# Windows of finished sums stored by SyncE, with ScalarE waiting for the accumulators, in a graph attention kernel

### What does this kernel compute?

```python
# one block: x + GAT(xn) + linear-attention mix(xn), then a mixture of 16 experts; 3125 nodes, 256 features,
# 50000 edges sorted by dst, 8 heads
xn = layernorm(x)
h = einsum('nf,hfd->hnd', xn, W); a_s, a_d = <h, att_src>, <h, att_dst>
e = leaky_relu(a_s[:, src] + a_d[:, dst], 0.2)
for each head:                      # edges plus one self loop per node
    m = segment_max(e, dst); ex = exp(e - m[dst])
    out = segment_sum(h[src] * ex / den[dst], dst)
    agg += softmax(gate)[head] * out
```

### What was edited?

- `agg_rows`, one slab for each step, becomes `agg_win`, one slab for each window. SyncE goes through the 196 windows, four at a time, reads from a table at which step each ends and in which of 16 slots its sum stands, waits for `acced` to reach it, and stores 128 KB. Each store waits for the second but last one.
- VectorE, which waited for the stores themselves before it wrote a half of `acc` anew, waits for `acc_free`. ScalarE raises it in two new stages, `release(0)` and `release(1)`, after waiting until the number of stores has reached a value that it loads from `step_tab`.
- The loads of flags, the stores of the maxima and of the mixed rows, and the last loads of the maxima move from SyncE to ScalarE's queue.
- Two new small parts on VectorE in the first stage work out the tables; a matmul and three instructions that made `last_row` go.
- In combine a plain load by SyncE takes the place of GpSimd's indirect gather of AG.

```diff
-        agg_rows = dram("agg_rows", (GROUPS * G, P, D))
-        cst = sb("cst", [P, 4 * P + 16 + SJ + 2 * NT + 1 + HG * H + 2 * E + 2 * P + G + 4])
-        ident, tri, ones, same_win = (cst[:, i * P:(i + 1) * P] for i in range(4))
-        o = 4 * P
+        agg_win = dram("agg_win", (NP // DW, P, D))
...
+                        pool.wait_ge(steps_in, 1)
+                        pool.dma_start(win_last.rearrange("j p -> p j"), last_step[:, :].bitcast(I32)).then_inc(s_chunk_row, 16)
+                    pool.wait_ge(s_chunk_row, 48)
                     pool.dma_start(chunk_row[:, :, :], step_chunk.rearrange("(o i) n -> o i n", o=1)).then_inc(s_chunk_row, 16)
+                    pool.dma_start(win_end[:, :], win_last.rearrange("(o j) p -> o (j p)", o=1)[:, 0:WINDOWS]).then_inc(s_chunk_row, 16)
...
-                    for j in range(2):
-                        line.do(dve.tensor_scalar(by_tile[:, j, :], tile_win[:, j, :], cnt[:, j:j + 1], None, ALU.mult))
                     dve.sem_inc(steps_in, 1)
-                    dve.wait_ge(steps_ps, 1)
-                    line.do(dve.tensor_scalar(last_row[:, :], pE[:, 448:448 + NT], float(DW), dst_no, ALU.mult, ALU.add))
...
+                    def window_ends():
+                        dve.wait_ge(s_chunk_row, 80)
+                        line.do(dve.tensor_scalar(win_slot[:, :], win_end[:, :], 2 * HG - 1, None, ALU.bitwise_and))
+                        line.do(dve.tensor_scalar(win_end[:, :], win_end[:, :], 1.0, None, ALU.add))
+
+                    def windows_done():
+                        by_step = chunk_row[:, 0, :].rearrange("o (q s j) -> o j q s", s=G, j=SJ)
+                        for j in range(SJ):
+                            for i in range(2):
+                                line.do(dve.tensor_scalar(places[:, i, j * P // G:(j + 1) * P // G], by_step[:, j, :, i * HG], -1.0, float(HG * i), ALU.mult, ALU.add))
+                        line.do(dve.tensor_tensor(halves[:, 1, :, :], places[:, :, :], group_start.unsqueeze(1).to_broadcast([1, 2, SP_ // G]), ALU.add))
+                        line.do(dve.tensor_scalar(halves[:, 0, :, :], halves[:, 1, :, :], 1.0, None, ALU.add))
+                        line.do(dve.tensor_scalar(halves[:, :, :, :], halves[:, :, :, :], 1, None, ALU.arith_shift_right))
+                        for i in range(2):
+                            line.do(dve.tensor_scalar(step_tab[:, :, G + 1 + 2 * i:G + 3 + 2 * i].rearrange("o g c -> o c g"), halves[:, :, i, :], 16.0, 16.0, ALU.mult, ALU.add))
...
-                                dve.wait_ge(s_agg[k % VA], turns_of(k))
+                                dve.wait_ge(acc_free, k - VA + 1)
...
+                    def release(i):
+                        def stage(g):
+                            if g == 0:
+                                return
+                            at = step_tab[0:1, g - 1, G + 3:G + 5] if i == 0 else step_tab[0:1, g, G + 1:G + 3]
+                            stored = nc.values_load_multi_w_load_instructions(at, engines=(mybir.EngineType.Activation,), min_val=16, max_val=16 * (WINDOWS + 1))[1]
+                            for c in range(2):
+                                act.wait_ge(s_agg[c], stored[c])
+                            act.sem_inc(acc_free, 1)
+                        return stage
+
+                    def load_flags(g):
+                        wait(act, stat, g - V2, TOP)
+                        act.dma_start(flg[:, g % V2, :], flag_rows[g * G * H:(g + 1) * G * H, :]).then_inc(s_flg[g % V2], 16)
+
+                    @node_tile
+                    def store_x2(t):
+                        wait(act, mixed, t)
+                        act.dma_start(row(mix_rows, t), hx[:, t % 2, :]).then_inc(s_x2[t % 2], 16)
+
+                    def store_top(g):
+                        wait(act, td_in, g)
+                        if g:
+                            act.wait_ge(s_top, 16 * g)
+                        by_half = top_rows.rearrange("(t s) w -> t (s w)", s=HG)[2 * g:2 * g + 2, 0:P * MW]
+                        act.dma_start(by_half.rearrange("i (p c) -> p i c", c=MW), topd[:, g % V2, :, :]).then_inc(s_top, 16)
+                    tops = top_rows[:, 0:DW * MW].rearrange("n (d c) -> n d c", c=MW)[:, :, 0:H + 1]
+
+                    def load_tops(g):
+                        if g == GROUPS - 1:
+                            act.wait_ge(s_top, 16 * GROUPS)
+                            for j in range(SJ):
+                                n = min(P, GROUPS * G - j * P)
+                                act.dma_start(ml[0:n, j, :, :], tops[j * P:j * P + n, :, :]).then_inc(s_top, 16)
...
-                    groups([(1, fifth), (1, last_flags), (1, last_max), (3, keep_den(1)), (1, mean_square), (1, copy_h), (0, copy_as), (1, shrink), (1, exps), (0, copy_eq),
-                            (2, keep_den(0)), (1, copy_top), (0, copy_on)])
+                    groups([(0, load_flags), (2, release(0)), (1, fifth), (1, last_flags), (1, last_max), (3, keep_den(1)), (2, store_top), (1, mean_square), (1, copy_h), (0, copy_as),
+                            (2, release(1)), (1, shrink), (1, exps), (1, store_x2), (0, copy_eq), (2, keep_den(0)), (1, copy_top), (0, copy_on), (2, load_tops)])
...
+                    for c in range(2):
+                        sp.sem_inc(s_agg[c], 16)
...
-                    def store(i):
-                        def stage(g):
-                            k = 2 * g + i
-                            for q in range(PARTS):
-                                wait(sp, acced, g, i * HG + (q + 1) * HP)
-                                sp.dma_start(agg_rows[k * HG + q * HP:k * HG + (q + 1) * HP, :, :].rearrange("s p f -> p s f"),
-                                             acc[:, k % VA, q * HP:(q + 1) * HP, 0:D]).then_inc(s_agg[k % VA], 16)
...
-                    groups([(0, load_flags), (2, load_tops), (1, store_x2), (2, store(0)), (1, store_top), (2, store(1))])
+                    sums = acc[:, :, :, :].rearrange("p v s f -> p (v s) f")
+                    for w in range(WINDOWS - 4, -1, -4):
+                        ends = nc.values_load_multi_w_load_instructions(win_end[0:1, w:w + 4], engines=(mybir.EngineType.SP,), min_val=1, max_val=STEPS)[1]
+                        slots = nc.values_load_multi_w_load_instructions(win_slot[0:1, w:w + 4], engines=(mybir.EngineType.SP,), min_val=0, max_val=2 * HG - 1)[1]
+                        for i in range(3, -1, -1):
+                            n = WINDOWS - 1 - w - i
+                            sp.wait_ge(s_agg[n % 2], 16 * (n // 2 + 1))
+                            sp.wait_ge(acced.sem, ends[i])
+                            sp.sem_inc(s_gate, 1)
+                            sp.dma_start(agg_win[w + i, :, :], sums[:, ds(slots[i], 1), 0:D].rearrange("p c f -> p (c f)")).then_inc(s_agg[n % 2], 16)
...
+                    def load_sums(t, c, r):
+                        if isinstance(t, int) and t < 2:
+                            return
+                        sums_to(t, c)
+
+                    def sums_to(t, c):
+                        wait(sp, agg_in, t - 2)
+                        m = (WINDOWS * DW - (NT - 1) * P) if isinstance(t, int) and t == NT - 1 else P
+                        rows_of = row(agg_win.rearrange("w (d h) f -> (w d) (h f)", h=H), t)
+                        sp.dma_start(AG[0:m, c, :, :].rearrange("p h f -> p (h f)"), rows_of[0:m, :] if m < P else rows_of).then_inc(s_AG[c], 16)
...
+                    sums_to(0, 0)
                     for k in range(KD):
                         sp.dma_start(W[:, k, :, :], a["W"][:, k * P:(k + 1) * P, :].rearrange("h p d -> p h d")).then_inc(consts.sem, 16)
+                    sums_to(1, 1)
...
-                    pipeline(sp, NT, [(0, load_x), (7, store)])
+                    pipeline(sp, NT, [(0, load_sums), (0, load_x), (7, store)], extra=3)
...
-
-                    def gather(t, c, r):
-                        wait(pool, agg_in, t - 2)
-                        pool.sem_inc(s_gate, 1)
-                        pool.tensor_copy(lr[:, c:c + 1], col(last_row, t)).then_inc(lr_in.sem, 1)
-                        wait(pool, lr_in, t)
-                        pool.sem_inc(s_gate, 1)
-                        pool.indirect_dma_start(AG[:, c, :, :].rearrange("p h f -> p (h f)"), None,
-                                                agg_rows.rearrange("s (d h) f -> (s d) (h f)", h=H), at_row(lr[:, c:c + 1])).then_inc(s_AG[c], 16)
...
-                    pipeline(pool, NT, [(0, gather), (2, with_x), (3, with_bias), (6, with_beta), (8, scatter)])
+                    pipeline(pool, NT, [(2, with_x), (3, with_bias), (6, with_beta), (8, scatter)])
```

More of the change, by code:

```diff
@@ L43 @@
 HP = HG // PARTS
-TAB = 20
+TAB = 21
 BIG = 1e30
@@ L181, in build @@
         xs_rows, ys_rows = dram("xs_rows", (E * PART + 2 * P, D)), dram("ys_rows", (SLOTS, D))
-        agg_rows = dram("agg_rows", (GROUPS * G, P, D))
```

(65 more changed lines are left out.)

### What does the profiler show before the change?

The page is one execution under the profiler, slowest core; times in us unless marked ns, Lnnn a source line. Parts: engine busy times, 40 slices in busy tenths (PEclk is TensorE's granted clock), DMA queues, the critical chain, the costliest instruction groups (busy, mean ns, idle before and its releaser), DMA issues. The chain is left out here.

```text
span 1556.8 us, 30254 instructions
## 1 busy us (share of the span) xinstructions
PE 1181.1 (76%) x6192; PEld 956.0 (61%) x6193; DVE 998.2 (64%) x2854; ACT 497.6 (32%) x1969; POOL 707.7 (45%) x782
## 2 busy tenths in 40 slices
PE   5995566989888887766675399999992699999600
PEld 4664344666666665544453388888881699999500
DVE  6565345878877776755666468999965244444367
ACT  2552221333232232222221455565531122323200
POOL 1002666556666566666610256767663011111363
PEclk9997577999999999978988699999995799999855
DMA  5143565777777777766656843343413972222254
GB/s 186 45 92 100 111 186 169 235 228 237 236 225 232 222 223 217 220 191 205 207 161 158 258 137 117 134 148 129 143 62 101 343 257 71 71 70 71 67 163 142
DMA packets 219210, 255.68 MB, mean 164 GB/s; under 512 B 57205, under 2 KB 193016, under 8 KB 215640
## 3 DMA queue, kind: packets, MB, share of 16 engines
q1 hardware_dynamic: 177464, 140.79, 28.6%
q0 software_dynamic: 30992, 103.79, 22.6%
q10 hardware_dynamic: 10640, 9.86, 2.1%
HBM read 139.69 MB, written 114.67 MB: 163 GB/s over the span
## 5 line engine op out<-in xcount | busy, mean ns | idle before, releaser
L740 POOL DMA_INDIRECT rows<-node_rows,srcT x391 | 404.7, 1035 | 236.5 <-issue 117.8
L1053 PE MATMUL pO<-rows,pw 128*128 x1184 | 348.5, 422 | 56.8 <-DVE acc L836 37.3
L836 DVE SCALAR_TENSOR_TENSOR acc<-acc,rsc,pO 128x257 f32<-128x257 f32 x592 | 281.8, 476 | 114.2 <-PE pO L1053 53.8
L1053 PEld LDWEIGHTS pO<-rows,pw 128*128 128x128 f32 x1184 | 220.7, 206 | 115.3 <-issue 89.5
L1413 PE MATMUL pW_<-W_again,aT 128*128 128x256 f32 x800 | 181.6, 380 | 0.9 <-DVE res L1481 0.8
L1413 PEld LDWEIGHTS pW_<-W_again,aT 128*128 128x128 f32 x800 | 148.5, 191 | 20.0 <-DVE res L1481 1.7
L1859 POOL DMA_DIRECT2D ys_rows<-ye x64 | 34.7, 542 | 236.7 <-DVE ye L1810 232.7
L1775 PEld LDWEIGHTS pHe<-xeT,w1e 128*128 128x128 f32 x1024 | 127.5, 196 | 12.7 <-DVE w1e L1800 9.5
L1775 PE MATMUL pHe<-xeT,w1e 128*128 128x128 f32 x1024 | 128.3, 280 | 8.8 <-DVE xeT L1793 8.8
L1749 ACT ACTIVATE hT<-pHe,b 128x128 f32<-128x128 f32 x256 | 73.2, 368 | 191.4 <-PE pHe L1775 188.8
L1784 PE MATMUL pYe<-w,hT 128*128 x512 | 122.5, 383 | 1.0 <-issue 0.9
(11 more groups left out here) (332 smaller groups left out, 1941.9 us busy)
## 6 DMA issues: line engine op xcount, KB each, us to landing
agg_rows<-acc SPq DMA_DIRECT2D x296, 256.0 KB
w<-in_ffn_w SPq DMA_DIRECT2D x32, 512.0 KB, 5.7
xe<-xs_rows ACTq DMA_DIRECT2D x64, 128.0 KB, 2.0
ys_rows<-ye POOLq DMA_DIRECT2D x64, 128.0 KB, 2.0
rows<-node_rows,srcT POOLq DMA_INDIRECT x391
node_rows<-xna SPq DMA_DIRECT2D x25, 136.0 KB
xna<-in_x SPq DMA_DIRECT2D x5, 640.0 KB, 11.8
mix_rows<-hx SPq DMA_DIRECT2D x25, 128.0 KB
```

The lines of the kernel that those rows point to most:

```text
L740: pool.indirect_dma_start(rows[:, k % RING, :], None, node_rows[:, :], at_row(srcT[:, k:k + 1])).then_inc(s_rows[k % len(s_rows)], 16)
L836: dve.scalar_tensor_tensor(out=acc[:, k % VA, s % HG, 0:D + 1], in0=before, scalar=rsc[:, g % V2, s:s + 1], in1=pO[n % PB][:, 0:D + 1], op ...
L1053: pe.matmul(pO[n % PB][:, 0:D + 1], pw[:, s // HG, s % HG, :], rows[:, ds(at[s % 4], 1), 0:D + 1].rearrange("p c f -> p (c f)"), start=Tru ...
```

### What were the times without the change?

| | before |
|---|---|
| median of 3 runs | 1474.23 us (1471.39 to 1474.81) |
| span of the profiled execution | 1556.8 us |
| TensorE, VectorE, ScalarE, GpSimd busy | 76%, 64%, 32%, 45% |
| DMA | 255.68 MB, mean 164 GB/s |
| stores `agg_rows<-acc` | 296 of 256.0 KB, 187.6 to 843.0 us |
| gathers `rows<-node_rows` | 391, mean 1035 ns of GpSimd each |
| gathers `AG<-agg_rows` | 25, median 5.8 us from issue to landing |

### What did the forecast say?

Edge stage bound by TensorE and VectorE chained in program order, late groups by the ring of gathered rows. Sum -12 + 17 + 5 - 7 = +3, plus about +3 for register loads: 1480 us, range 1447 to 1505.

### What happened to the run time?

Run time went up by 5.6%.

| | before | after |
|---|---|---|
| median | 1473.34 us (1471.39 to 1474.81, 4 runs) | 1553.95 us (1549.31 to 1559.73, 4 runs) |
| ratio | | 1.0556, 95% interval 1.0526 to 1.0587 |
| span of the profiled execution | 1556.8 us | 1558.0 us |
| DMA moved | 255.68 MB | 203.29 MB |

The change made the kernel 81 us slower. The two spans look alike only because the profiled execution of before was a slow one (1556.8 us, against runs of 1471 to 1475): its groups in the edge stage took 14 to 30 us each. After the change it runs from 182.6 to 861.6 us, 679.0 us. That is +99.7 us of a difference of 96.2 us in span, so the whole loss lies there, and 94 us of it in the first 21 groups (411 us against 317).

The account below looks back on a forecast made before the run.

Parts of the forecast that it names:

- the cost of loading registers: Loading registers on ScalarE: about +3 us, added after the other terms' sum of +3.
- ScalarE's waits for the stores and its issues: First 21 edge groups: store waits delay scaling and exponential, 21 x (0.5 to 1.2) us; with three moved issues 10 to 25.
- The new register loads: Loading registers on ScalarE: about +3 us on top of the other terms.
- the three moved issues: Three issues per group moved to ScalarE, counted together with its store waits in 10 to 25 us.
- Gathers that land sooner: Edge stage, nearly all after 600 us: 5 to 20 us back, entered in the sum as -12.
- The maxima fetched later: End of edge stage: ScalarE fetches the maxima from 836 instead of 831 us and VectorE waits, +5 us.
- Small transfers no longer behind two gathers, and GpSimd's sum sooner: Start of combine: GpSimd's sum, waited for 4.28 us, comes sooner; small transfers no longer behind AG's gathers; -7 us in all.

Follow-up runs that it names:

- second trace of before: The kernel before, unchanged, run again for a trace whose span is that of the timed runs: 1463.56 us (one run), span 1461.8 us.
- shifted kernel: The kernel before with 80-byte table rows, the whole table beginning one word (4 bytes) later: 1632.32 us (one run) against 1472.41.

### Why was the prediction wrong?

The forecast was 1480 us with a range of 1447 to 1505, even between faster and slower; 1553.95 us were measured.

**The step that failed: the cost of loading registers.** The sum had about 3 us for it, for the new loads alone. The main cause of the measured outcome is that the change made the old loads slow. It widened the rows of the per-group table from 20 to 21 words (`TAB`), so that three rows in four no longer start on a multiple of 16 bytes. ScalarE's load of 16 values went from a median of 1.02 us to 3.7, and each of TensorE's four loads of four values in a group from 0.33 to 1.0 us. With the slots put in rows of 64 bytes and all else as changed, the kernel took 1474.61 us instead of 1553.95: 75 to 79 of the 81 us are this one constant. Put into the old kernel alone, it cost 122 us. An estimate of ScalarE's share is 27 slow loads x 2.7 us = 73 us, all in series, because the copies, the release and the scaling factors that VectorE waits for stand behind that load in ScalarE's order. How much of the loss TensorE's loads carry was not separated. Among the first 21 groups, those with a slow load took 20.5 us on average and those with a fast one 16.7, which is 3.8 us for a load of ScalarE's that is 2.7 us longer.

The rest of the sum is judged where this cause is out of the way, by the changed kernel with the table cut in two. It was 5.4 us above its own before, where +6 was forecast. The parts below are read from one trace of each kernel, and those two spans are 13.7 us apart (1475.5 and 1461.8).

- **ScalarE's waits for the stores and its issues, forecast at 10 to 25 us: the place was about right, the mechanism was not.** The first 21 groups took 16.5 us in the median instead of 15.0, 30 us in all (347 - 317). The prediction had ScalarE wait at the top of a group for a window that ends in step 15 of the group just done, until its sum had landed. ScalarE never waited for a store: in all 72 releases, in this trace and in that of the change, the release followed 0.53 to 0.54 us after the load of its two counts had ended. The release at the top asks for the counts at the middle of the group before, 8 steps earlier than assumed. The release in the middle stood behind the slots and the 16 copies, and VectorE waited 52.2 us for it, in 27 groups, each time ahead of the ninth sum. With that release moved ahead of them the kernel took 1460.12 us, and about half of the 30 us was gone (333 - 317 is left).
- **The new register loads, forecast at 3 us: probably too little.** From the start of its load to the release, each release took 1.03 us of ScalarE in the median. In either order of release and copies this stands ahead of the scaling factors. With the release first, VectorE took these up 11.0 us after the first sum of a group, where it was 10.2 before. That is the size of what is left in each group, 15.8 us against 15.0. It was not tried by itself, nor were the three moved issues, for which the forecast had nothing left: 21 x (0.5 to 1.2) us alone is 10.5 to 25.2.
- **Gathers that land sooner, forecast at 5 to 20 us back: right.** The last 15 distances between groups came to 234 us instead of 250. From 620 to 740 us before, ScalarE waited 49.1 us for gathers and GpSimd 9.1 us for their landing; in the changed kernel with the table cut in two, with a third of the stores, it was 25.5 and 1.2 us in that stretch.
- **The maxima fetched later, forecast at +5 us: right.** VectorE waited 4.72 us for them after the change and 4.4 with the table cut in two, and the last group took 16.3 us instead of 12.0 from its first sum to its last.
- **Small transfers no longer behind two gathers, and GpSimd's sum sooner, forecast at -7 us: both happened, and brought less.** From the store of the window maxima to the issue of their reload it was 5.38 us before (776.41 to 781.79) and 2.15 after (875.64 to 877.79), and from last sum to first product of combine 32.5 us before and 28.7 after, -4. VectorE's wait for GpSimd's sum, 2.27 us in the second trace of before, was gone. But it now waited 6.00 us for the plain load of the third tile of sums, where it had waited 2.95 us for the gather of before, and from the first product to that sum it was 22.1 us before and 23.2 after.

Most of this sum could be read from the profile, though the trace it was read from showed the early groups slower than they run (367 us for the first 21, where the second trace has 317). What was not in any row of before is the table's alignment: a constant in the diff that changed the duration of instructions which the change did not touch.

### What carries over to other kernels?

When a diff adds a column to a table that engines load into registers, look at where each row starts before at anything else; pad the row or keep the new columns in a table of their own. Here ScalarE's idle stretch ahead of its copies grew from 1.06 us to about 4 in three groups of four, whatever the profile named as its end. Growth in such a fixed rhythm, with nothing new to wait for, was an instruction of the engine's own queue that had become slower: look up the lines between. And a release for another engine belongs ahead of the bulk work in the order of the engine that gives it, which here paid only once nothing slower stood in the same order (1553.95 and 1553.16 us with misaligned loads, 1474.61 and 1460.12 us with aligned loads).

### What did the runs show of the hardware?

- A load of 16 words from SBUF into ScalarE's registers took 1.02 us where it started on a multiple of 16 bytes, and 3.4 us or more where it started 4, 8 or 12 bytes off one: all three are alike (medians 3.7, 3.8 and 3.9 us after the change). The load of four words on TensorE took 0.33 and 1.0 us. A load of two words took 0.49 us in the median and one of a single word 0.28 us. By word this is 0.06 us in the fast load of 16, and 0.23 to 0.28 us in the misaligned loads (3.7 / 16, 1.0 / 4) and in those of one or two words, as if the words were fetched four at a time in the first and singly in the others. That is a reading of the durations and was not tested further. The Trainium skill (Runtime: NRT & Kernel Launch, section "Instruction fetch mechanics") puts a register load at about 200 ns for each register even in bulk, which it says of loads from HBM. The misaligned loads from SBUF here come near that (3715 ns / 16 = 232 ns), the aligned loads do not (64 ns). The Trainium skill (DMA: Bandwidth & Descriptors, section "Latency and other measured facts") has a floor of about 600 ns for `tensor_load`; the loads of one word here took 0.28 us, and the measurement decides.
- The loads take longer in some stretches, and the slow ones by more. In the shifted kernel the first two, ahead of the first stored sum, took 3.69 and 3.71 us, and most of the later ones, with every sum stored, about 5.9. In the changed kernel, with a third of the stores, it stayed at 3.4 to 4.6 us. Aligned loads took longer too: in the second trace of before they went from 1.02 us to 1.7 to 2.5 us in the last eleven groups. In the changed kernel with the table cut in two they stayed at 1.0 to 1.4. That the stores do this was not tried by itself; it would account for the width costing 122 us in the kernel before and only 75 to 79 in the changed one.
